# Attention on TensorE in steps of one key tile instead of two

### What does this kernel compute?

```python
# x: (2, 8192, 1024), 16 heads of 64
def attn(x):                                     # x is layernorm(x)
    xh = x.reshape(B, T, 16, 64)
    xc = xh - mean(xh, axis=1)                   # over the tokens
    corr = softmax(einsum('bthd,bThd->bhtT', xc, xc))
    return einsum('bhtT,bThd->bthd', corr, xh).reshape(B, T, D)

x = x + attn(layernorm(x))
# q(.,4,3) and q(.,5,10) round to short floating-point formats
h = relu(q(einsum('bsd,hd->bsh', q(layernorm(x)), q(w1)) + q(b1)))     # D 1024 -> 4096
y = q(einsum('bsh,dh->bsd', q(h), q(w2)) + q(b2))                      # 4096 -> 1024
x = x + dropout(y)                               # fixed mask, scale 1.25
```

### What was edited?

TensorE goes through the phase in two half steps: scores of one key tile, values and denominators of the tile two before it, then half of the phase's feed-forward matmuls. The semaphore of the values counts key tiles instead of pairs, and its waits on ScalarE, VectorE and the DMA queue are adapted. The sums for the second layer norm, once a slice, move from behind the values to ahead of the scores of their phase.

```diff
--- before.py
+++ after.py
@@ -135,7 +135,7 @@
             sp.wait_ge(S["qk"], (n - 1) * NKT)
         sp.dma_start(out=t["kb"][n % 2], in_=t["Kd"][n % NP]).then_inc(S[f"l_k{n % 2}"], 16)
         if n >= 2:
-            sp.wait_ge(S["av"], (n - 1) * NPH)
+            sp.wait_ge(S["av"], (n - 1) * NKT)
         sp.dma_start(out=t["vb"][n % 2], in_=t["Vd"][n % NP]).then_inc(S[f"l_v{n % 2}"], 16)
 
     def load_wpiece(j):
@@ -333,7 +333,7 @@
 
     def evacuate(n):
 
-        v.wait_ge(S["av"], (n + 1) * NPH)
+        v.wait_ge(S["av"], (n + 1) * NKT)
         v.tensor_copy(t["num"], t["nd"]).then_inc(S["ev_nd"], 1)
         v.tensor_copy(t["den"], t["sm"]).then_inc(S["ev_sm"], 1)
 
@@ -481,7 +481,7 @@
                     ln2_rstd(s - 1)
                 a.wait_ge(S["qk"], k + 1)
                 if k >= NE:
-                    a.wait_ge(S["av"], (k - NE) // 2 + 1)
+                    a.wait_ge(S["av"], k - NE + 1)
                 a.activation(t["e"][k % NE], t["sc"][k % 2], AF.Exp, bias=t["shift"], scale=1.0
                              ).then_inc(S["exp"], 1)
     ln2_rstd(NS - 1)
@@ -522,28 +522,24 @@
                             tile_position=(h * 64, 0))
         ins.then_inc(S["qk"], 1)
 
-    def values(n, i):
-
-        vb = t["vb"][n % 2]
-        te.wait_ge(S["exp"], n * NKT + 2 * i + 2)
-        if i == 0:
+    def values(n, kt):
+
+        vb, e = t["vb"][n % 2], t["e"][(n * NKT + kt) % NE]
+        te.wait_ge(S["exp"], n * NKT + kt + 1)
+        if kt == 0:
             te.wait_ge(S[f"l_v{n % 2}"], 16 * (n // 2 + 1))
             if n:
                 te.wait_ge(S["ev_nd"], n)
-        for kt in (2 * i, 2 * i + 1):
-            e = t["e"][(n * NKT + kt) % NE]
-            for h in range(2):
-                te.matmul(t["nd"][h * 64:(h + 1) * 64, :], vb[:, kt * 128 + h * 64:kt * 128 + (h + 1) * 64],
-                          e[:, h * SW:(h + 1) * SW], start=(kt == 0), stop=(kt == NKT - 1),
-                          tile_position=(0, h * 64))
-        if i == 0 and n:
+        for h in range(2):
+            te.matmul(t["nd"][h * 64:(h + 1) * 64, :], vb[:, kt * 128 + h * 64:kt * 128 + (h + 1) * 64],
+                      e[:, h * SW:(h + 1) * SW], start=(kt == 0), stop=(kt == NKT - 1),
+                      tile_position=(0, h * 64))
+        if kt == 0 and n:
             te.wait_ge(S["ev_sm"], n)
-        for kt in (2 * i, 2 * i + 1):
-            e = t["e"][(n * NKT + kt) % NE]
-            for h in range(2):
-                ins = te.matmul(t["sm"][h * 64:(h + 1) * 64, :], t["ones64"],
-                                e[:, h * SW:(h + 1) * SW], start=(kt == 0), stop=(kt == NKT - 1),
-                                tile_position=(0, h * 64))
+        for h in range(2):
+            ins = te.matmul(t["sm"][h * 64:(h + 1) * 64, :], t["ones64"],
+                            e[:, h * SW:(h + 1) * SW], start=(kt == 0), stop=(kt == NKT - 1),
+                            tile_position=(0, h * 64))
         ins.then_inc(S["av"], 1)
 
     def ln2_sums(s):
@@ -582,18 +578,20 @@
         for i in range(NPH):
             if i == 0:
                 te.wait_ge(S["kcent"], n + 1)
-            scores(n, 2 * i)
-            scores(n, 2 * i + 1)
-            if i:
-                values(n, i - 1)
-            elif n:
-                values(n - 1, NPH - 1)
             if s and p == 0 and i == 8:
                 ln2_sums(s - 1)
-            if s:
-                for u, k in FFN_AT[p * NPH + i]:
-                    ffn(s - 1, u, k)
-    values(NPAIR - 1, NPH - 1)
+            for h in range(2):
+                scores(n, 2 * i + h)
+                if i:
+                    values(n, 2 * i + h - 2)
+                elif n:
+                    values(n - 1, NKT - 2 + h)
+                if s:
+                    work = FFN_AT[p * NPH + i]
+                    for u, k in (work[len(work) // 2:] if h else work[:len(work) // 2]):
+                        ffn(s - 1, u, k)
+    values(NPAIR - 1, NKT - 2)
+    values(NPAIR - 1, NKT - 1)
     ln2_sums(NS - 1)
     for u in range(NU):
         for k in range(last_k(u) + 1):
```

### Where does the old version spend its time?

How to read it: one execution, slowest core, us unless ns; L and a number is a source line. 1 busy time by engine, 2 the same in 40 slices (tenths; PEclk the granted TensorE clock), 3 DMA queues, 4 the chain that set the end, 5 groups by cost and what they waited for, 6 DMA issues and landing times.

```text
span 2778.3 us, 45326 instructions; the slowest of 8 cores (2762.9 to 2778.3 us)
## 1 busy us (share of the span) xinstructions
PE 2330.1 (84%) x14829; PEld 802.6 (29%) x15008; DVE 1475.0 (53%) x1894; ACT 2038.5 (73%) x2153; POOL 252.9 (9%) x242
## 2 busy tenths in 40 slices
PE   3534888888889999999899999999899999993557
PEld 1212222222223333333333333333233333331113
DVE  4553667767656664232376662222756642226885
ACT  1223999999998888888888888888888888881000
POOL 2321111111100000000000000100000000000000
PEclk7766999999999999999999999999999999996779
DMA  7997444545432221232322222223222222210114
GB/s 227 292 305 268 172 165 169 172 163 171 168 114 99 97 98 77 107 121 97 115 88 99 96 88 101 112 88 104 109 99 73 81 81 92 103 56 33 58 42 133
DMA packets 82319, 342.73 MB, mean 123 GB/s; under 512 B 8368, under 2 KB 28848, under 8 KB 67760
## 3 DMA queue, kind: packets, MB, share of 16 engines
q1 hardware_dynamic: 70064, 297.87, 31.3%
q0 software_dynamic: 12032, 41.95, 4.5%
HBM read 281.07 MB, written 58.72 MB: 122 GB/s over the span
## 4 chain that ended last, share of the span: by engine, by line
PE 55%; ACT 15%; issue 12%; DVE 11%; DMA 6%; ACTq 1%; DVEq 0%; SPq 0%; POOL 0%; POOLq 0%
PE sc L520 17%; ACT e L485 14%; PE nd L536 14%; PE aux L575 13%; PE sm L544 11%; DMA resid<-x_tok 5%; DVE st L298 2%; DVE tc L285 1%; DVE tb L284 1%; DVE ta L382 1%; DVE ta L372 1%; DVE tb L279 1%; DVE xq L286 1%; ACT kst L457 1%; DVE ta L371 1%
## 5 line engine op out<-in xcount | busy, mean ns | idle before, releaser
L485 ACT ACTIVATE e<-sc 128x1024 bf16<-128x1024 f32 x2048 | 1966.8, 1021 | 292.0 <-PE sc L520 276.5
L520 PE MATMUL sc<-kb 64*128 64x512 bf16 x4096 | 755.7, 383 | 148.9 <-ACT e L485 103.1
L536 PE MATMUL nd<-e,vb 128*64 128x512 bf16 x4096 | 637.8, 391 | 1.1 <-ACT e L485 0.5
L544 PE MATMUL sm<-e,ones 128*64 128x512 bf16 x4096 | 613.7, 379 | 0.0
L520 PEld LDWEIGHTS sc<-kb 64*128 64x128 bf16 x4096 | 223.0, 93 | 800.6 <-issue 786.9
L575 PE MATMUL aux<-xq,w1t 128*128 128x512 bf16 x934 | 289.7, 412 | 110.2 <-DVE ta L382 56.9
L544 PEld LDWEIGHTS sm<-e,ones 128*64 128x64 bf16 x4096 | 232.4, 110 | 210.9 <-issue 4.7
L575 PE MATMUL aux<-hq,w2t 128*128 128x512 bf16 x935 | 261.7, 384 | 18.0 <-issue 10.2
L400 DVE TENSOR_SCALAR ta<-aux,b2q 128x512 f32<-128x512 f32 x32 | 24.0, 750 | 419.9 <-PE aux L575 419.9
L536 PEld LDWEIGHTS nd<-e,vb 128*64 128x64 bf16 x4096 | 144.8, 108 | 244.9 <-issue 244.9
L382 DVE TENSOR_SCALAR ta<-aux,b1q 128x512 f32<-128x512 f32 x128 | 95.8, 749 | 161.5 <-PE aux L575 132.2
(11 more groups left out here) (65 smaller groups left out, 1282.2 us busy)
## 6 DMA issues: line engine op xcount, KB each, us to landing
kb<-Kd SPq DMA_DIRECT2D x32, 2048.0 KB, 9.0
vb<-Vd SPq DMA_DIRECT2D x32, 2048.0 KB, 11.6
resid<-x_tok SPq DMA_DIRECT2D x16, 2048.0 KB, 16.7
wl<-w_piece SPq DMA_DIRECT2D x64, 512.0 KB, 4.2
w1t<-w1q SPq DMA_DIRECT2D x128, 256.0 KB, 2.7
w2t<-w2q SPq DMA_DIRECT2D x32, 1024.0 KB, 5.4
Vd<-vst POOLq DMA_DIRECT2D x16, 1024.0 KB, 16.3
Kd<-kst SPq DMA_DIRECT2D x16, 1024.0 KB, 11.7
```

Of the source, the lines that this page charges most:

```text
L485: a.activation(t["e"][k % NE], t["sc"][k % 2], AF.Exp, bias=t["shift"], scale=1.0).then_inc(S["exp"], 1)
L520: ins = te.matmul(t["sc"][k % 2][:, h * SW:(h + 1) * SW], kb[rows, kt * 128:(kt + 1) * 128], kb[rows, s * SW:(s + 1) * SW], start=True, st ...
L536: te.matmul(t["nd"][h * 64:(h + 1) * 64, :], vb[:, kt * 128 + h * 64:kt * 128 + (h + 1) * 64], e[:, h * SW:(h + 1) * SW], start=(kt == 0), ...
L544: ins = te.matmul(t["sm"][h * 64:(h + 1) * 64, :], t["ones64"], e[:, h * SW:(h + 1) * SW], start=(kt == 0), stop=(kt == NKT - 1), tile_pos ...
```

### What were the times without the change?

| what | value |
|---|---|
| time, median of 3 runs | 2805.08 us (2786.23 to 2969.47) |
| profiled execution: its time, its span | 2779.85 us, 2778.3 us |
| TensorE matmul (PE) busy | 2330.1 us, 84% |
| ScalarE (ACT) busy | 2038.5 us, 73% |
| VectorE (DVE) busy | 1475.0 us, 53% |
| chain that ended last, by engine | PE 55%, ACT 15%, issue 12%, DVE 11%, DMA 6% |
| exponentials (L485) | 2048, 1021 ns each, 1966.8 us |
| scores (L520), values (L536), denominators (L544) | 4096 matmuls each, 383, 391, 379 ns each |

### What did the forecast say?

TensorE was taken to bound phases with feed-forward, ScalarE those without: +120 us from doubled shape changes less 30 to 50 us of ScalarE idle time, about +70 on 2805, so 2873 us, range 2780 to 2925.

### What happened to the run time?

Change in run time: +3.4%.

The changed kernel takes 2886.39 us (median of 4 runs, 2885.4 to 2890.58) against 2795.65 us for the kernel before on the same chip: a ratio of 1.0345, 95% interval 1.0286 to 1.0404. It is slower: 91 us by the medians, about 96 us (80 to 113 by the interval) by the ratio, which leaves out executions in which some cores ran at a lower granted clock.

What follows compares the result with a forecast made beforehand.

Steps and rivals of the forecast that it cites:

- What bounds the phase: Attention: TensorE bounds phases with feed-forward (about 2.29 us, ScalarE needs under 1.9); ScalarE sets the first slice's pace, 1.97 us a pair.
- The price of a change of shape: TensorE, feed-forward phases: about 0.10 us exposed per tile-shape change, 0.03 values to sums; 0.34 to 0.35 us a phase, doubled.
- The waits that go: Feed-forward phases: TensorE's waits for ScalarE vanish, saving 0.17 against 0.35 us; 2.47 us a phase, +120 us over 672 phases.
- The gain without feed-forward: 352 phases without feed-forward: ScalarE's idle time closes, 0.08 to 0.14 us a phase, -30 to -50 us.
- The sum: Whole kernel: +120 us with feed-forward and -30 to -50 without give about +70 on 2805, forecast as 2873 us.
- The rival that short groups hide the changes of shape: Feed-forward phases stay at 2.12 us without waits; time falls by 115 + 35 to about 2655 us; over 2% faster: 0.13.
- The rival that finer waits and signals cost the time: Experiments' rival: twice the TensorE-ScalarE waits and signals cost the time; old order with them would take 2860 to 2890 us.

### Why was the prediction right?

The main cause of the loss: in a phase (a pair of key tiles) with feed-forward, TensorE is the bound, and going round scores, values, sums and feed-forward twice instead of once doubles the changes of tile shape, each of which leaves about 0.10 us of TensorE idle. The kernel went from 2795.65 to 2886.39 us, ratio 1.0345. With nothing altered in the changed kernel but the shape of the feed-forward matmuls (two of 64 output partitions, as the values have, for one of 128) the ratio to the kernel before fell to 0.9873, 131 us less by the two ratios.

- **What bounds the phase.** The prediction took TensorE as the bound where there is feed-forward and ScalarE where there is none. That held. In the changed kernel TensorE holds 77% of the chain that ended last and ScalarE 2%, and the exponentials wait 340.7 us in all for scores; in the first query slice ScalarE runs 64 exponentials in 59.86 us with an idle gap of 0.77 us.
- **The price of a change of shape.** It was read from one phase of the kernel before as 0.10 us between groups that differ in shape and 0.03 between two of one shape. It held in groups half as long: with feed-forward visited once a phase instead of twice, which takes one change away, a phase took 2.365 us instead of 2.478, so 0.113 us for one change; with the feed-forward in the shape of values and sums, which takes two away, it took 2.268, so 0.105 us for each. The Trainium skill, page "TensorEngine Tiling (Array Packing)", section Key Properties, says that "Mode switching requires drain: Changing tiling mode (not just tile) drains the TensorE". The trace agrees: the next weights load beside the running matmuls when the shape stays (0.21 us ahead) and only with the matmuls that need them when it changes (0.01 us ahead). Whether the drain or the late load makes up the 0.10 us, no run here tells apart.
- **The waits that go.** The prediction said that the waits for ScalarE would vanish and that this saves less than the changes of shape cost: 0.17 against 0.35 us a phase. In the kernel before, the step from scores to values takes 0.53 us where nothing waits and 0.69 on average over 189 feed-forward phases, so TensorE waited 0.16 us a phase there; in the changed kernel the step takes 0.32 us, and scores wait 4.4 us in the whole kernel. The phase grew from 2.281 to 2.478 us, +0.196 where +0.18 was forecast, +131 us in 669 phases where +120 was forecast for 672. Both levels that were forecast, 2.29 and 2.47, lie within 0.01 us of these. (The 103.1 us that scores waited for exponentials in the kernel before are no measure of it: 52.0 of them lie between 300 and 800 us, nearly all in the first slice, where ScalarE sets the pace.)
- **The gain without feed-forward.** 30 to 50 us were forecast. In the first slice a phase went from 1.98 to 1.87 us; summed over the 355 phases without feed-forward, the two traces differ by 38 us. With the one-tile order in those phases alone the kernel took 2752.87 us, ratio 0.9884: 32 us (28 to 36), the lower end. ScalarE went from 1.97 to 1.87 us a pair of key tiles, not to the 1.83 that the upper end stood for.
- **The sum.** +120 less 30 to 50 was rounded down to +70, and forecast as 2873 us. Read from the starts of scores in the two traces, the parts are +131 us for the later pace of the feed-forward phases, +12 for the beginnings of the slices' feed-forward, where TensorE stands still for longer than before and the granted clock then is lower, and -38 without feed-forward: +105 us, where the spans of the two profiled executions differ by 107 (2885.1 and 2778.3) and the ratio gives +96 (80 to 113). So the rise was put 26 us too low by the ratio, 35 by the traces. What made it low is the feed-forward phases (131 for 120), the beginnings of the slices (12, which it did not have) and the rounding (70 for 80). That 2873 us lies only 13 us under the measured 2886 is in part luck: the 2805 us that the forecast counts from lie 15 us above the 2790 that the ratio implies for the kernel before.
- **The rival that short groups hide the changes of shape**, worth a fall to 2655 us, needed 0.10 us to be covered in groups of two matmuls. They were not covered: 0.31 to 0.33 us from start to start for some 0.21 us of work. The rival that finer waits and signals cost the time fell as well: with the semaphores of the changed kernel and the order of the one before, the ratio to the kernel before was 0.9994 (0.9983 to 1.0005).

What was not tried is the one-tile order with the feed-forward in both the new shape and at one visit a phase, so how far these savings add up is open.

### What carries over to other kernels?

On an engine that is the bound, count per round what it pays beside its work: here the distance from start to start less the columns' time, which is 0.10 us where the tile shape changes and 0.01 to 0.03 where it stays. A finer interleaving that removes waits for another engine is worth it only if those waits (here 0.16 us a phase, 2.28 less the 2.12 of TensorE's own steps) exceed the extra changes (0.33 us: 2.39 against 2.06 us for the same work where nothing waits); where the other engine sets the pace the changes cost nothing here, and the finer order gained 32 us there. Putting neighbouring matmuls into one shape, even as twice as many instructions, can take the change away and keep the finer order.

### What did the runs show of the hardware that was not expected?

Splitting a 128 x 128 matmul into two of 64 output partitions cost no time that shows: four of the halves and the change of shape to the scores behind them took 0.53 us from start to start (1500.22 to 1500.75), where two full matmuls took 0.54 in the kernel before. From values to sums 0.03 us is left exposed, but from sums to feed-forward in the same shape only 0.01 (0.22 us from start to start for some 0.21 of work).

A smaller effect was read from the traces only. In the changed kernel TensorE reaches a slice's feed-forward before its input is normed, and stands still; after it the granted clock is lower. Timeline, then the window of the ten microseconds around it:

```profile
1433.43 0.58 PE L571 MATMUL aux<-xq,w1t 128*128 128x512 bf16 x1 [3.08 <-DVE xq L286]
1433.95 0.61 PE L520 MATMUL sc<-kb 64*128 64x512 bf16 x2
1434.48 0.64 PE L534 MATMUL nd<-e,vb 128*64 128x512 bf16 x2
1434.91 0.64 PE L540 MATMUL sm<-e,ones 128*64 128x512 bf16 x2
1435.48 1.03 PE L571 MATMUL aux<-xq,w1t 128*128 128x512 bf16 x2
...
1430.00:1440.00 10.00, 6.92 (x27) 0.66 0.08 26
```

After a wait of 3.08 us scores, values and sums of one tile take 0.53, 0.43 and 0.57 us from start to start (0.32, 0.24 and 0.31 in the stretch at 1501 us), and the granted clock of the window is 0.66, a mixture of full speed (2.4 GHz) and half (1.2 GHz). The kernel before waits 1.22 us at that place and its windows there show 1.00. The first 34 phases of this slice's feed-forward, over the score matmuls, in the kernel before and in the changed one:

```profile
1404.19:1483.01 78.82, 24.23 (x136) 1.00 0.26 88
...
1421.64:1511.90 90.26, 27.18 (x136) 0.96 0.22 77
```

At the later pace of 2.281 and 2.478 us a phase they would take 77.6 and 84.3 us, so this beginning costs 1.3 and 6.0 us; over the three slices the changed kernel loses 12 us more here than the one before. Whether the wait or something else let the clock fall was not tried.
